# Two orders of instructions in the last steps of an attention stage: GpSimd's residual additions, VectorE's weight subtractions

## The chip, the cores and the metric

The kernel runs on all 8 cores of one Trainium2 chip. Every core does the same program on its own two of the 16 sequences; nothing is exchanged. A core has TensorE (PE in the rows: matrix products, PEld its weight loads), VectorE (DVE), ScalarE (ACT), GpSimd (POOL) and SyncE (SP, which here issues the transfers). Each engine works through its own list of instructions in order, and they wait for each other through semaphores. The metric is the device time in microseconds of the slowest core; the median of several executions counts.

## What is computed

Two transformer layers over x of shape (16, 256, 512), float32. Layer 0, with modulation vectors from the condition, 16 heads of 32:

```
ada = silu(cond) @ Wada.T + bada            # gamma1, gamma2, scale1, scale2, shift1, shift2
x = x + attn(ln(x) * (scale1 + 1) + shift1) * gamma1
h = gelu_tanh((ln(x) * (scale2 + 1) + shift2) @ Wfc1.T + bfc1)
x = x + (h @ Wfc2.T + bfc2) * gamma2
```

Here attn normalises each head's queries and keys to unit length, adds the mask, takes the softmax over 256 keys, multiplies by the values and projects by Wproj with bproj. Layer 1 is attention with 8 query heads, one key head and rotary angles, and a gated MLP, both behind a modulated RMS norm. Only the end of layer 0's attention is touched by the change.

## The kernel before

**Precision and weights.** Float32 products are made of three: every operand is kept as a high part, rounded to a format that TensorE takes fast, and a low part, the difference; `split_products` (L152) adds high by high, high by low and low by high. Weights come through a ring of nine slots: SyncE loads a piece of 128 x 1024, ScalarE copies its high part (`split_high`, L126), VectorE subtracts to get the low part (`split_low`, L131, the instruction of L134). This subtraction reads both inputs from the core's main memory.

**Tokens.** A core's 512 tokens are four tiles t of 128 rows; tiles 0 and 1 are its first sequence, 2 and 3 its second.

**Attention 0** runs in steps u. A step's unit is four heads and one half (128) of a sequence's queries, and it is handled as two "pairs" of heads, numbered n = 2u and 2u + 1 (`half_unit`, L409). One pair passes through all engines over four steps:

- TensorE makes the scores (`scores0`, L877);
- VectorE adds the mask and takes the maxima (`score_max0`, L1360, the instruction of L1367);
- ScalarE takes the exponentials and their sums (`softmax0`, L618, L623);
- VectorE inverts the sums of two pairs at once (`denominators0`, L1376, L1381), one step later;
- GpSimd multiplies the probabilities by the inverses (`even_two`, L500, L505);
- TensorE transposes the probabilities (`transposes_two`, L894, L901), another step later;
- ScalarE or VectorE copies the transposed pair out of TensorE's accumulator (`take_two`, L636 and L1390, L1394); pairs in `COPIES_ON_ACT` and all even ones go to ScalarE;
- TensorE multiplies by the values every second step (`values0`, L912, L922); ScalarE takes the high part of the result (`output_high`, L647, L650), VectorE the low part (`output_low`, L1401, L1404).

The order on each engine is written out by hand: VectorE's step is L1541 to L1577, GpSimd's L541 to L551, ScalarE's L724 to L744, TensorE's L1124 to L1137. Between these, TensorE has other work by the table `FILL0` (L167): ("out", 0) at step 12 and ("out", 1) at step 14 are the output projections of tiles 0 and 1 (`project_out`, L926), the modulation rows stand earlier, and ("h", MLP0, 0, p) at step 18 are the transposes of the normalised tiles 0 and 1 (`transposes_h`, L842, L849). After the steps come the projections of tiles 2 and 3, which begin at L930 with a bias product, and the MLP. `keep_busy` (L399, L403) puts products without a use ahead of some work by the table `BUSY`.

**The residual of tiles 0 and 1.** VectorE scales the projection by gamma1 (`scale_output`, L1407, L1413) at the step behind its fill; GpSimd adds it to x (`add_residual`, L527, L529) behind the multiplies of the steps in `ADDS0` (L189); VectorE takes the statistics of the sum (`statistics`, L1212, L1215 to L1221) at the steps in `RESIDUALS0` (L169); GpSimd takes the inverse root (`reciprocal_root`, L490, L493) behind its step 16; VectorE normalises both tiles at step 17 (`normalise`, L1228, L1231).

**Weights inside attention 0.** `A0_SPLITS` (L443) puts one piece at each of the steps 4, 5, 12, 13, 14, 15 and 17 for ScalarE, and one step later for VectorE: two of the projection, five of the MLP.

Of the kernel before, what the change touches and what calls it, by code (L numbers as in the profile page):

```python
# [158 lines left out]
def wait(eng, sem, value):  # L159
    if value > 0:  # L160
        eng.wait_ge(sem, value)
# [4 lines left out]

FILL0 = [[("k", 3)], [], [("v", 2), ("rows", 1)], [], [("v", 3)], [], [("rows", 2), ("gamma",)], [], [("turn", 2)], [("rows", 3)],  # L167
         [], [("turn", 3)], [("out", 0)], [], [("out", 1)], [], [], [], [("h", MLP0, 0, 0), ("h", MLP0, 0, 1)]]
RESIDUALS0 = {13: [("stats", 0)], 16: [("stats", 1)]}  # L169

FILL1 = [[("qa", 3)], [], [], [], [], [], [], [("out1", 0)], [("out1", 1)], [], []]
LAST0 = NJ - 2
# [8 lines left out]
def on_act(h):  # L181
    return h % 2 == 0 or h in COPIES_ON_ACT
# [3 lines left out]
    return sum(on_act(h) == act for h in range(upto))  # L186


ADDS0 = (12, 15)  # L189
STEPS0, STEPS1 = PAIRS + 3, GROUPS + 3  # L190
USES = ([(n, t) for n in "qk" for t in range(TB)]
        + [("h", 0, 1, 0), ("h", 0, 1, 1), ("v", 0), ("v", 1), ("q", 2), ("k", 2), ("t", 0), ("t", 1), ("q", 3)])
# [26 lines left out]
def two_layers(nc, io, out):  # L219
    with ExitStack() as ctx:  # L220
        def sb(name, shape, dt=F32):
            return ctx.enter_context(nc.sbuf_tensor(name + "_sb", shape, dt))
# [4 lines left out]
        stream = WeightStream(nc, ctx, sem, io)  # L227
# [55 lines left out]
        stats, mv = sb("stats", [P, TT, 6]), sb("mv", [P, TT, 2])  # L283
# [131 lines left out]
        def turned_probs(n):  # L415
            first, qc = half_unit(n)
            return (pT[:, first:first + 2, :, qc * P:(qc + 1) * P],
                    bank("p", n)[:, :].rearrange("p (j k q) -> p j k q", j=2, k=TB))
# [24 lines left out]
        A0_SPLITS = {4: proj_pieces[0], 5: proj_pieces[1]} | {(12, 13, 14, 15, 17)[i]: n for i, n in enumerate(fc1_first)}  # L443
        A1_SPLITS = {1: gated_first[0], 4: gated_first[1], 7: gated_first[2], 9: gated_first[3]}

        with nc.Block() as block:
# [38 lines left out]
            def _(pool):  # L485
# [14 lines left out]
                def even_two(n):  # L500

                    first, qc = half_unit(n)
                    pool.wait_ge(a0.rd_ready, n + 1)
                    p = prob[:, first:first + 2, qc, :]
                    pool.tensor_tensor(p, p, rd[:, first:first + 2, qc:qc + 1].to_broadcast([P, 2, L]), ALU.mult).then_inc(a0.even_ready, 1)  # L505
# [21 lines left out]
                def add_residual(t):  # L527
                    pool.wait_ge(a0.out_taken, t + 1)
                    pool.tensor_tensor(x[:, t, :], x[:, t, :], xn[:, t, :], ALU.add).then_inc(x1_ready, 1)  # L529
# [11 lines left out]
                for u in range(1, PAIRS + 1):  # L541
                    for n in range(2 * (u - 1), 2 * u):
                        even_two(n)
                    if u in ADDS0:
                        add_residual(ADDS0.index(u))
                    if u == 4:
# [632 lines left out]
            def _(dve):  # L1179
# [127 lines left out]
                def take_q(t):  # L1307
                    dve.wait_ge(q_ready, t + 1)
                    dve.wait_ge(qv_bias_loaded, 16)
                    dve.tensor_tensor(qk[:, t, 0:C], bank("q", t)[:, :], qbias, ALU.add).then_inc(q_taken, 1)  # L1310
# [5 lines left out]
                def square_sums(t):  # L1316
                    dve.wait_ge(sq_ready, t + 1)
                    dve.tensor_reduce(ss[:, t, :], square[:, :].rearrange("p (h d) -> p h d", d=D0), AX, ALU.add).then_inc(ss_ready, 1)
# [71 lines left out]
                def take_two(n):  # L1390
                    out, ps = turned_probs(n)
                    dve.wait_ge(a0.p_ready, n + 1)
                    wait(dve, a0.pv_ready, n // 4 - 1)
                    dve.tensor_copy(out, ps).then_inc(a0.p_dve, 1)  # L1394
# [146 lines left out]
                for u in range(STEPS0 + 1):  # L1541
                    if u < PAIRS:
                        score_max0(2 * u)
                        score_max0(2 * u + 1)
                    if u == 0:
                        square_sums(2)
                        take_q(3)
                    if 1 <= u <= PAIRS:
                        denominators0(2 * (u - 1))
                    if u % 2 == 0 and 2 <= u // 2 + 1 < GROUPS:  # L1550
                        heads_low(u // 2 + 1)
                    for use in FILL0[u - 1] if u else ():
                        after(use)
                    if u - 1 in A0_SPLITS:
                        stream.split_low(dve, A0_SPLITS[u - 1])
                    if 4 <= u < STEPS0 and u % 2 == 0:
                        output_low(a0, "o", u // 2 - 2)
                    if 2 <= u < PAIRS + 2 and not on_act(2 * (u - 2) + 1):
                        take_two(2 * (u - 2) + 1)
                    if u == 2:  # L1560
                        first_guess(1)
                        newton_step(1)
                        newton_step(1)
                    if u == 3:
                        newton_step(1)
                        inverse_norms(1)
                        unit_queries(2)
                    if u == 4:
                        unit_queries(3)
                    for what, t in RESIDUALS0.get(u, ()):  # L1570
                        if what == "add":
                            add_scaled(a0.out_taken, t, x1_ready)
                        else:
                            statistics(MLP0, t, x1_ready, t + 1)
                    if u == 17:
                        normalise(MLP0, 0)
                        normalise(MLP0, 1)  # L1577
# [160 lines left out]
```

## Time and profile before

| | us |
|---|---|
| median of 3 runs | 424.88 (424.01 to 425.14) |
| the profiled execution | 425.57 |
| its span on the slowest core (core 2) | 423.8 |
| spans of the other cores | 421.4 to 422.4 |
| TensorE busy | 401.1 (95%) |
| VectorE busy | 246.5 (58%) |
| ScalarE busy | 203.7 (48%) |
| GpSimd busy | 92.3 (22%) |

The span runs from the first to the last instruction of the core; the execution's time is longer by what lies around it. Busy shares are means over the whole span, in which the stages differ: attention 0 lies between about 50 and 120 us, and there VectorE and GpSimd are far busier than their means. The mean granted clock of core 2 was 0.995, that of the others 0.999 or 1.000.

### The profile page before, as it was taken

Reading aid. Unit: us, or ns where it says so; the run is one execution under the profiler, and the core shown is the slowest. Engines: PE = TensorE matmul, PEld = TensorE weight load, DVE = VectorE, ACT = ScalarE, POOL = GpSimd, SP = SyncE. Lnnn points to the kernel's source line nnn. Section 1 sums busy time; section 2 is a strip of 40 time slices with the busy share of each in tenths; the row PEclk is TensorE's granted clock in tenths of the full one; section 3 lists DMA queues with packets and bytes.
Section 4 is the critical chain, followed back from the end, with each engine's and each line's share of the span. In section 5 each row is a group of like instructions: output and inputs, shape, how many; then the busy total and the mean of one; then the engine's idle time right before and its main releaser. Section 6 shows DMA issues by size and latency. Waiting matters only on the chain.

```text
span 423.8 us, 6482 instructions; the slowest of 8 cores (421.4 to 423.8 us)
## 1 busy us (share of the span) xinstructions
PE 401.1 (95%) x2366; PEld 317.6 (75%) x2366; DVE 246.5 (58%) x584; ACT 203.7 (48%) x446; POOL 92.3 (22%) x86
## 2 busy tenths in 40 slices
PE   6799898988999999999999888989999999999997
PEld 6578675655779988888888656779888888888875
DVE  2679799897976555412777858673535324433322
ACT  2553678997755658432215778314423323323220
POOL 1012057665912600000114566400000000000000
PEclk9999999999999999999999989999999999999999
DMA  8995452670005324333033320002325133130002
GB/s 218 297 337 183 138 161 82 170 249 3 0 2 151 99 56 145 86 70 119 2 79 120 92 56 3 2 15 89 108 88 148 49 101 109 43 97 2 1 0 99
DMA packets 10847, 40.99 MB, mean 97 GB/s; under 512 B 1208, under 2 KB 1336, under 8 KB 9664
## 3 DMA queue, kind: packets, MB, share of 16 engines
q1 hardware_dynamic: 10816, 40.58, 32.4%
q8 instruction: 19, 0.31, 0.3%
q14 instruction: 12, 0.10, 0.1%
HBM read 39.52 MB, written 1.06 MB: 96 GB/s over the span
## 4 chain that ended last, share of the span: by engine, by line
PE 68%; DVE 8%; ACT 6%; issue 4%; POOL 2%; ACTq 0%; POOLq 0%; DVEq 0%
PE psF L154 12%; PE psF L156 12%; PE psF L155 12%; PE psS L154 8%; PE psS L156 8%; PE psS L155 8%; PE psF L1045 2%; ACT prob_sb L632 2%; ACT prob_sb L623 2%; PE psS L1034 1%; POOL prob_sb L505 1%; DVE prob_sb L1367 1%; PE psF L901 1%; PE psF L824 1%; POOL x_sb L529 1%
## 5 line engine op out<-in xcount | busy, mean ns | idle before, releaser
L155 PE MATMUL psF<-hl_sb,ring_high 128*128 128x512 f32 (+1 forms) x200 | 73.5, 367 | 0.0
L156 PE MATMUL psF<-hh_sb,ring_low 128*128 128x512 f32 (+1 forms) x200 | 73.4, 367 | 0.0
L154 PE MATMUL psF<-hh_sb,ring_high 128*128 128x512 f32 (+1 forms) x200 | 73.4, 367 | 0.0
L134 DVE TENSOR_TENSOR ring_low<-ring_raw,ring_high 128x1024 fp32r<-128x1024 f32 (+1 forms) x53 | 66.0, 1258 | 10.1 <-ACT ring_high L129 10.1
L129 ACT ACTIVATE ring_high<-ring_raw 128x1024 fp32r<-128x1024 f32 (+1 forms) x53 | 54.5, 1041 | 5.6 <-DMA ring_raw<-qkvT 5.2
L154 PE MATMUL psS<-ring_high,uh 128*128 128x512 f32 x112 | 44.5, 398 | 0.2 <-DVE ring_low L134 0.2
L156 PE MATMUL psS<-ring_high,ul 128*128 128x512 f32 x112 | 44.3, 396 | 0.0
L155 PE MATMUL psS<-ring_low,uh 128*128 128x512 f32 x112 | 44.3, 396 | 0.0
L505 POOL TENSOR_TENSOR prob_sb<-prob_sb,rd_sb 128x512 f32<-128x512 f32 x32 | 37.9, 1207 | 26.1 <-DVE rd_sb L1381 26.1
L154 PE MATMUL psF<-ring_high,hh_sb 128*128 128x512 f32 (+1 forms) x104 | 40.4, 389 | 2.9 <-DVE ring_low L134 1.4
L155 PEld LDWEIGHTS psF<-hl_sb,ring_high 128*128 128x128 f32 x200 | 37.5, 188 | 7.2
L154 PEld LDWEIGHTS psF<-hh_sb,ring_high 128*128 128x128 f32 x200 | 37.5, 188 | 7.0
L156 PEld LDWEIGHTS psF<-hh_sb,ring_low 128*128 128x128 f32 x200 | 37.5, 188 | 6.9
L1434 DVE TENSOR_TENSOR act<-psF,gate 128x512 f32<-128x512 f32 x14 | 9.7, 694 | 56.7 <-PE psF L156 56.7
L493 POOL TENSOR_TENSOR rstd_sb<-var_sb,minus_half_sb 128x1 f32<-128x1 f32 x16 | 11.4, 713 | 129.5 <-DVE var_sb L1226 92.0
L156 PE MATMUL psF<-ring_high,hl_sb 128*128 128x512 f32 (+1 forms) x104 | 39.2, 377 | 0.0
L155 PE MATMUL psF<-ring_low,hh_sb 128*128 128x512 f32 (+1 forms) x104 | 39.2, 377 | 0.0
L623 ACT ACTIVATE prob_sb<-prob_sb,nmax_sb 128x256 f32<-128x256 f32 x64 | 31.8, 502 | 8.5 <-DVE nmax_sb L1367 8.4
L681 ACT ACTIVATE act<-psF,small_sb 128x256 f32<-128x256 f32 (+1 forms) x22 | 12.5, 568 | 42.4 <-PE psF L156 41.9
L694 ACT ACTIVATE uh<-act 128x512 fp32r<-128x512 f32 x16 | 10.1, 631 | 45.2 <-DVE act L1434 45.2
L154 PEld LDWEIGHTS psF<-ring_high,hh_sb 128*128 128x128 f32 x104 | 19.6, 188 | 8.9 <-DVE ring_low L134 2.1
L154 PEld LDWEIGHTS psS<-ring_high,uh 128*128 128x128 f32 x112 | 21.0, 188 | 5.6 <-DVE ring_low L134 0.7
(173 smaller groups left out, 718.4 us busy)
## 6 DMA issues: line engine op xcount, KB each, us to landing
ring_section<-WadaT SPq DMA_DIRECT2D x4, 1024.0 KB, 17.9
ring_raw<-fc1T SPq DMA_DIRECT2D x8, 512.0 KB, 8.1
ring_raw<-fc2T SPq DMA_DIRECT2D x8, 512.0 KB, 5.6
ring_raw<-gateT SPq DMA_DIRECT2D x8, 512.0 KB, 3.9
ring_raw<-upT SPq DMA_DIRECT2D x8, 512.0 KB, 3.8
ring_raw<-downT SPq DMA_DIRECT2D x8, 512.0 KB, 3.6
ring_raw<-qkvT SPq DMA_DIRECT2D x6, 512.0 KB, 16.6
ring_section<-firstT SPq DMA_DIRECT2D x2, 1024.0 KB, 9.3
```

The lines of the kernel that those rows point to most:

```text
L129: act.activation(self.high[n % RING][:, 0:width], self.raw[n % RING][:, 0:width], ACT.Copy).then_inc(self.high_ready, 1)
L134: dve.tensor_tensor(self.low[n % RING][:, 0:width], self.raw[n % RING][:, 0:width], self.high[n % RING][:, 0:width].bitcast(F32), ALU.subt ...
L154: pe.matmul(out, stat[0], mov[0], start=first, stop=False)
L155: pe.matmul(out, stat[0], mov[1], start=False, stop=False)
L156: return pe.matmul(out, stat[1], mov[0], start=False, stop=last)
L493: pool.tensor_tensor(rstd[:, t:t + 1], var[:, t:t + 1], minus_half[:, 0:1], ALU.pow).then_inc(rstd_ready, 1)
L505: pool.tensor_tensor(p, p, rd[:, first:first + 2, qc:qc + 1].to_broadcast([P, 2, L]), ALU.mult).then_inc(a0.even_ready, 1)
L623: ins = act.activation(prob[:, slot, qc, :], prob[:, slot, qc, :], ACT.Exp, scale=-1.0, bias=nmax[:, slot, qc:qc + 1], accum_out=den[:, sl ...
L632: ins = act.activation(prob[:, h % SLOTS, qc, :], ps[:, qc, :], ACT.Exp, bias=nmax[:, h % SLOTS, qc:qc + 1], accum_out=den[:, h % SLOTS, q ...
L681: act.activation(act32[:, n % 2, own], unit_bank(n), ACT.Gelu_apprx_tanh, bias=b1[:, j:j + 1]).then_inc(m0.act_ready, 1)
L694: act.activation(m.parts[j % len(m.parts)][0], act32[:, j % 2, :], ACT.Copy).then_inc(m.uh_ready, 1)
L1434: dve.tensor_tensor(act32[:, j % 2, :], hidden_bank("up", j), gate[:, j % 2, :], ALU.mult).then_inc(m1.act_ready, 1)
```

## The change

Two tables and one place in VectorE's step are altered; no instruction is added or taken away, and TensorE, ScalarE and SyncE keep their order.

```diff
-RESIDUALS0 = {13: [("stats", 0)], 16: [("stats", 1)]}
+RESIDUALS0 = {14: [("stats", 0)], 17: [("stats", 1)]}
...
-ADDS0 = (12, 15)
+ADDS0 = (13, 16)
...
                     for use in FILL0[u - 1] if u else ():
                         after(use)
-                    if u - 1 in A0_SPLITS:
-                        stream.split_low(dve, A0_SPLITS[u - 1])
                     if 4 <= u < STEPS0 and u % 2 == 0:
                         output_low(a0, "o", u // 2 - 2)
                     if 2 <= u < PAIRS + 2 and not on_act(2 * (u - 2) + 1):
                         take_two(2 * (u - 2) + 1)
+                    if u - 1 in A0_SPLITS:
+                        stream.split_low(dve, A0_SPLITS[u - 1])
```

VectorE at step 13 (L1413 is the scaled output of tile 0, L1394 the copy of pair 23, L134 a weight subtraction, L1215 to L1221 the statistics of tile 0; what follows is step 14):

```order
 L1381 RECIPROCAL rd_sb<-den_sb 128x4
 L1413 TENSOR_TENSOR xn_sb<-psF,gamma_sb 128x512
+L1394 COPY pT_sb<-psF 128x4x128
 L134 TENSOR_TENSOR ring_low_65<-ring_raw_74,ring_high_56 128x1024
-L1394 COPY pT_sb<-psF 128x4x128
-L1215 BN_STATS stats_sb<-x_sb 128x6
-L1217 MEMSET spacer_sb 128x1
-L1218 BN_AGGR mv_sb<-stats_sb 128x2
-L1221 TENSOR_SCALAR var_sb<-mv_sb 128x1
```

The copy stands ahead of the subtraction, and the statistics have left the step.

VectorE at the end of step 14 (L1404 is the low output part, L1394 the copy of pair 25):

```order
+L1381 RECIPROCAL rd_sb<-den_sb 128x4
+L1404 TENSOR_TENSOR hl_sb<-psF,hh_sb 128x256
+L1394 COPY pT_sb<-psF 128x4x128
 L134 TENSOR_TENSOR ring_low_66<-ring_raw_75,ring_high_57 128x1024
-L1404 TENSOR_TENSOR hl_sb<-psF,hh_sb 128x256
-L1394 COPY pT_sb<-psF 128x4x128
+L1215 BN_STATS stats_sb<-x_sb 128x6
+L1217 MEMSET spacer_sb 128x1
+L1218 BN_AGGR mv_sb<-stats_sb 128x2
+L1221 TENSOR_SCALAR var_sb<-mv_sb 128x1
```

The low output part and the copy stand ahead of the subtraction, and the statistics of tile 0 behind it. Step 6 has the same swap of low output part and subtraction, steps 15, 16 and 18 the like; at step 5 nothing stands between the two places. The statistics of tile 1 keep their place in VectorE's list, as nothing stands between the ends of steps 16 and 17.

GpSimd from step 5 on (L505 are the multiplies, two a step; L529 the additions of tiles 0 and 1, L493 the inverse roots):

```order
 L498 TENSOR_TENSOR qk<-qk,step_sb 128x512 x2
-L505 TENSOR_TENSOR prob_sb<-prob_sb,rd_sb 128x2x256 x16
+L505 TENSOR_TENSOR prob_sb<-prob_sb,rd_sb 128x2x256 x18
 L529 TENSOR_TENSOR x_sb<-x_sb,xn_sb 128x512
 L505 TENSOR_TENSOR prob_sb<-prob_sb,rd_sb 128x2x256 x6
 L529 TENSOR_TENSOR x_sb<-x_sb,xn_sb 128x512
-L505 TENSOR_TENSOR prob_sb<-prob_sb,rd_sb 128x2x256 x2
 L493 TENSOR_TENSOR rstd_sb<-var_sb,minus_half_sb 128x1 x4
```

Two multiplies, of pairs 24 and 25, go ahead of the first addition, and those of pairs 30 and 31, the last ones, ahead of the second.

## Rows read from the trace of the kernel before

**Rows 1.** Waits of TensorE from 120 us on: total us, times, longest; nine groups.

```profile
PE psS L1034 <- ACT prob_sb L632: 1.4, 3, 0.5
...
PE psS L154 <- DVE hl_sb L1254: 0.2, 1, 0.2
```

**Rows 2.** Timeline of TensorE: start us, us, engine, line, operation [idle before, releaser].

```profile
99.84 1.04 PE L901 MATMUL psF<-small_sb,prob_sb 128*128 128x128 f32 x8
...
102.61 1.07 PE L922 MATMUL psF<-pT_sb,v_sb 128*32 128x256 f32 x16 [1.18 <-DVE pT_sb L1394]
104.14 0.63 PE L901 MATMUL psF<-small_sb,prob_sb 128*128 128x128 f32 x4 [0.45 <-POOL prob_sb L505]
...
112.35 1.07 PE L922 MATMUL psF<-pT_sb,v_sb 128*32 128x256 f32 x16
...
119.04 1.09 PE L849 MATMUL psF<-small_sb,xn_sb 128*128 128x128 f32 x8
...
120.53 0.50 PE L154 MATMUL psF<-ring_high,hh_sb 128*128 128x512 f32 x1 [0.17 <-DVE hl_sb L1404]
```

**Rows 3.** Timeline of VectorE, steps 13 to 17, same columns.

```profile
100.04 0.69 DVE L1413 TENSOR_TENSOR xn_sb<-psF,gamma_sb 128x512 f32<-128x512 f32 x1 [1.64 <-PE psF L156]
100.65 1.22 DVE L134 TENSOR_TENSOR ring_low<-ring_raw,ring_high 128x1024 fp32r<-128x1024 f32 x1
101.78 0.69 DVE L1394 COPY pT_sb<-psF 128x512 f32<-128x512 f32 x1
103.03 0.69 DVE L1215 BATCH_NORM_STATS2 stats_sb<-x_sb 128x6 f32<-128x512 f32 x1 [0.56 <-POOL x_sb L529]
...
104.13 0.42 DVE L1367 CUSTOM_DVE_ANT_0 prob_sb<-psS,mask_sb 128x256 f32<-128x256 f32 x1
...
105.61 1.19 DVE L134 TENSOR_TENSOR ring_low<-ring_raw,ring_high 128x1024 fp32r<-128x1024 f32 x1
...
107.66 0.42 DVE L1367 CUSTOM_DVE_ANT_0 prob_sb<-psS,mask_sb 128x256 f32<-128x256 f32 x1
...
112.48 2.16 DVE L134 TENSOR_TENSOR ring_low<-ring_raw,ring_high 128x1024 fp32r<-128x1024 f32 x1 [0.36 <-ACT ring_high L129]
...
117.08 1.16 DVE L1231 TENSOR_SCALAR xn_sb<-x_sb,mv_sb,rstd_sb 128x512 f32<-128x512 f32 x2 [0.50 <-POOL rstd_sb L493]
```

**Rows 4.** Timeline of GpSimd, the same stretch.

```profile
100.81 2.18 POOL L529 TENSOR_TENSOR x_sb<-x_sb,xn_sb 128x512 f32<-128x512 f32 x1 [4.33 <-DVE xn_sb L1413]
102.96 2.03 POOL L505 TENSOR_TENSOR prob_sb<-prob_sb,rd_sb 128x512 f32<-128x512 f32 x2
105.77 2.93 POOL L505 TENSOR_TENSOR prob_sb<-prob_sb,rd_sb 128x512 f32<-128x512 f32 x2 [0.78 <-DVE rd_sb L1381]
...
112.28 1.27 POOL L529 TENSOR_TENSOR x_sb<-x_sb,xn_sb 128x512 f32<-128x512 f32 x1
113.52 3.02 POOL L505 TENSOR_TENSOR prob_sb<-prob_sb,rd_sb 128x512 f32<-128x512 f32 x2
116.50 1.16 POOL L493 TENSOR_TENSOR rstd_sb<-var_sb,minus_half_sb 128x1 f32<-128x1 f32 x2
```

**Rows 5.** Timeline of ScalarE at step 14: first exponential, then the high output part.

```profile
104.94 0.51 ACT L623 ACTIVATE prob_sb<-prob_sb,nmax_sb 128x256 f32<-128x256 f32 x1 [2.92 <-DVE nmax_sb L1367]
...
105.94 0.36 ACT L650 ACTIVATE hh_sb<-psF 128x256 fp32r<-128x256 f32 x1
```

**Rows 6.** Timeline of VectorE, ScalarE and TensorE around steps 6 and 7.

```profile
74.35 1.76 DVE L134 TENSOR_TENSOR ring_low<-ring_raw,ring_high 128x1024 fp32r<-128x1024 f32 x1 [0.16 <-ACT ring_high L129]
...
76.37 0.41 DVE L1367 CUSTOM_DVE_ANT_0 prob_sb<-psS,mask_sb 128x256 f32<-128x256 f32 x1
...
79.56 0.69 DVE L1394 COPY pT_sb<-psF 128x512 f32<-128x512 f32 x1 [0.28 <-PE psF L901]
...
75.19 0.39 ACT L650 ACTIVATE hh_sb<-psF 128x256 fp32r<-128x256 f32 x1
...
80.60 1.07 PE L922 MATMUL psF<-pT_sb,v_sb 128*32 128x256 f32 x16
```

## The prediction

> **What bounds the kernel now.** Read first who waits for TensorE and for whom TensorE waits. From 120 us to the end its waits are nine short groups, from 1.4 down to 0.2 us in total [rows 1]; nearly all of the last 300 us is TensorE's own work in a fixed order, and those waits are on work that TensorE itself fed. So a delay of TensorE near 120 us goes to the end one for one, and so does a gain. What the change moves lies ahead of that, in the last steps of attention 0. The second view is TensorE's timeline there [rows 2]: it waits 1.18 us for VectorE's copy of pair 23 before the values at 102.61, then 0.45 us for GpSimd at 104.14, has no wait at 112.35, transposes the first normalised half at 119.04, and begins the weight products of tile 2 at 120.53, 0.17 us late. The third is VectorE's and GpSimd's timelines side by side [rows 3, 4].
>
> Two readings of these set the arithmetic. **One port.** A weight subtraction takes 1.22 us at 100.65 but 2.16 us at 112.48, where GpSimd's addition (112.28 to 113.52, so 1.24 us) was running: it ended 1.12 us after that addition's end, and GpSimd's next multiply, recorded at 113.52, came after it [rows 3, 4]. The addition at 100.81 took 2.18 us for the same reason the other way round. So a subtraction and a GpSimd operation go one after the other, a waiting VectorE goes ahead of GpSimd's next one, and two multiplies alone take 2.03 us, 1.01 each. Copies and statistics don't collide: the statistics at 103.03 took 0.69 us beside a multiply. **VectorE's step.** Two pairs' maxima and the reciprocal take 1.48 us (104.13 to 105.61); GpSimd's first multiply starts 0.16 us after that point (105.77). A scaled output or a copy takes 0.61 us of VectorE, a subtraction 1.13, statistics 1.10 up to the next maximum (103.03 to 104.13). The subtraction, the low output part and the copy of step 14 take 2.05 (105.61 to 107.66), so the low part takes 0.31 [rows 3, 4].
>
> **The change part by part**, worked forward from the scaled output at 100.04 us, which waits for TensorE alone. Nothing is added or removed: no instruction, no transfer; only VectorE's and GpSimd's queues are reordered.
>
> *Step 13.* The copy of pair 23 now comes ahead of the subtraction: its transposes (99.84, 1.04 long) end at 100.88, so it runs 100.92 to 101.60 instead of from 101.78, and TensorE's values start 0.14 behind it, near 101.75 instead of 102.61: 0.86 us gained. GpSimd does the multiplies of pairs 24 and 25 before its addition, so the 0.45 us wait at 104.14 and its sister go too. The subtraction is asked for at 101.53; the addition, 100.81 to 102.05, holds the port; it ends at 102.05 + 1.12 = 103.17. VectorE no longer waits for the addition's statistics here, so step 14's maxima start at 103.09 instead of 104.13: 1.04 us gained.
>
> *Step 14.* Maxima and reciprocal to 104.57. Next is now the low output part, which needs ScalarE's high part. ScalarE starts its softmax 0.81 us after the maxima began, the high part 1.00 later and for 0.36 [rows 5]: 103.09 + 0.81 + 1.00 + 0.36 = 105.26. Before, the subtraction that began at 105.61 covered this (high part ready at 106.30); now VectorE stands idle 0.7 us. Low part and copy to 105.27 + 0.92 = 106.2; the subtraction then finds GpSimd's multiplies (104.73 to 106.75) and waits 0.5, ending near 107.85. Then the statistics of tile 0, 1.10. Step 15's maxima start at **108.87 instead of 107.66**: of the sum 1.10 + 0.7 + 0.5 - 1.04 = 1.2 to 1.3 us lost, the three additions are what the step took over, and the gain of step 13 is gone.
>
> *Steps 15 and 16.* Reciprocal to 110.35, GpSimd's multiplies of pairs 28 and 29 from 110.51 to 112.53. The scaled output of tile 1 and the copy of pair 27 run to 111.57, where the subtraction is asked for 0.06 us after GpSimd took its second multiply (at 111.51): it ends at 112.53 + 1.12 = 113.65, and the reciprocal of pairs 30 and 31 stands behind it. GpSimd: 113.82 to 115.84. TensorE's values at 112.35 stay about there, as ScalarE's copy ahead of them waits for two softmaxes, 108.87 + 0.81 + 2.00 = 111.7; so the copy of pair 29 is done by 115.1 and the next subtraction waits for the port to 115.84, ends at 116.96. Only then comes the second addition, to 118.1; it ended at 113.52 before. If the 0.06 us go the other way, or the addition goes first at 115.84, the same seven port holders stand in another order and the end stays within 0.2.
>
> *Step 17.* Now on the path: statistics 1.10 (119.2), GpSimd's root 0.58 (half of 1.16, 116.50), the second normalisation 0.58 (half of 1.16, 117.08), the step to TensorE 0.15: **120.6 instead of 119.04**, 1.56 us [rows 2 to 4]. The low output part that follows the normalisations ends near 120.9, before TensorE has done its eight transposes and bias product, so the wait of 0.17 at 120.53 and the break in the pipeline it made go: 1.3 us left. The gain that pairs 30 and 31 leave GpSimd 0.7 us earlier (115.84, before 116.54) buys nothing: TensorE then waits some 2 us for the normalised tiles.
>
> *The Trainium skill here.* "Perfetto Trace Analysis", section "GPSIMD Engine Instruction", advises timing GpSimd by the spacing of starts rather than by reported spans. By spans (1.27 for the addition, 1.03 and more for a multiply) the chain would end about 0.2 us later; the rows agree with the spacing, since 1.24 is where the next record starts.
>
> *Step 6* (the same swap with the projection's second piece). Before, the subtraction ran 74.35 to 76.11 while ScalarE's high part, 75.19 to 75.58, came out; now VectorE waits for that part, then subtracts: 75.61 + 0.31 to 75.93, 76.0 + 1.13 to 77.1, and step 7's maxima start at 77.1 instead of 76.37 [rows 6]. The copy at 79.56 had 0.28 us of slack ahead; it slips about 0.36 and ends at 80.6, and TensorE's values, at 80.60 without a wait, need it 0.14 earlier: 0.14 us lost, between 0 and 0.4. At step 5 nothing stands between the two places; at step 18 the subtraction is for a weight piece not used before tile 3 is done: nothing.
>
> **Sum**: 1.3 + 0.14 = 1.4 us longer. The profiled execution took 425.57 us (span 423.8 and 1.8 around it) and would take 427.0; on the median of 424.88 that is **426.3 us**, slower by 0.33%.
>
> **Rivals.** (1) *Step 14 covers itself*: ScalarE's high part is there in time or the port is free, so step 15 starts no later than 107.66. For it: VectorE idled only 0.56 us there before (at 103.03). Against: the 0.81 + 1.36 of [rows 5] against 1.48 of maxima leave nothing to cover it. Then the port's chain starts 1.2 us earlier, the addition ends at 116.9 and TensorE's transposes start at 119.35; with the 0.17 gone that is level, 424.9 to 425.1 with step 6. It decides at one point: whether the maxima of step 15 start before 107.7. With one of the two waits gone it is 425.6. Both are no change. (2) *The gain of step 13 stays* to 120 us: TensorE's waits of 1.18, 0.45 and 0.17 [rows 2] shrink or go and no new one comes: 1.0 to 1.8 off, 423.1 to 423.9, say 423.4. Against it: statistics, root and normalisation of tile 1 now can't start before the last multiply. (3) *Two ends late*: the port is handed over less well than at 112.48, each subtraction after a multiply costing 0.2 to 0.3 more over four of them: 427.2. "SBUF — State Buffer" of the Trainium skill, section "Who interferes with whom", says that whichever starts first keeps the shared port for its whole instruction; the trace agrees (2.16 against 1.22).
>
> **How the numbers follow.** Forecast with its own spread (425.8 to 426.9) 0.60; rival 1 in both its forms 0.27; rival 2 0.05; rival 3 0.08. The range 424.6 to 427.2 leaves out rival 2 and the tails. A change under 0.3% (1.3 us) can't be told from none here; the forecast lies just beyond it, so a quarter of its chance falls to "within". Slower by over 0.3%: 0.45 + 0.08 = 0.53; within: 0.15 + 0.27 = 0.42; faster: 0.05, rival 2.
>
> **What would show it.** In the changed trace: TensorE's wait before the values of step 14 shrinks from 1.18 to about 0.3 and the waits on GpSimd's multiplies at pairs 24 and 25 are gone; VectorE idles about 0.7 us before the low output part of step 14, released by ScalarE; its maxima of step 15 start about 8.8 us after the scaled output of tile 0 (7.6 before); the second addition ends 18.1 us after it (13.5); TensorE waits about 2 us for a normalised tile before its transposes (no wait now). I am wrong if step 15's maxima start no later than before, if that last wait is under 1 us, or if TensorE's granted clock falls in that wait, which would add to the loss.

## The result and the profile after

The changed kernel took 427.99 us (median of 4 executions, 426.9 to 428.17), the kernel before on the same chip 424.97 (4, 424.01 to 425.14): ratio 1.0065, interval 1.0047 to 1.0083, so 3.0 us slower. The forecast was 426.3 with a range to 427.2. The sign was right, the size was less than half of what came, and the time lies outside the range. Here and below, times, ratios and counts leave out executions in the chip's slower state, in which cores of one die show a lower mean clock (down to 0.81) and the time is some per cent longer. The profiled execution took 428.17 us. Its cores differ among themselves:

```profile
core 0: 424.3 us, clock 0.996
core 1: 424.1 us, clock 0.996
core 2: 422.8 us, clock 1.000
core 3: 422.9 us, clock 1.000
core 4: 423.1 us, clock 1.000
core 5: 426.4 us, clock 0.991
core 6: 425.7 us, clock 0.995
core 7: 423.4 us, clock 0.999
```

This is the span and the mean granted clock of each core. Before, seven of eight lay at 421.4 to 422.4 us. Now the four cores at 0.999 or 1.000 need 422.8 to 423.4, about 1 us more, and the other four 424.1 to 426.4. So there are two losses: one that every core has, and one that only some have, together with a lower clock. Core 5 sets the time. Its TensorE timeline (start, duration, line [idle before, releaser]):

```profile
96.55 0.50 PE L930 MATMUL psF<-bias_parts_sb,ones_sb 128*128 128x512 f32 x1
...
101.59 1.07 PE L922 MATMUL psF<-pT_sb,v_sb 128*32 128x256 f32 x16 [0.32 <-DVE pT_sb L1394]
104.46 0.39 PE L890 MATMUL psS<-qkT_high 32*128 32x256 f32 x4 [0.78 <-DVE nmax_sb L1367]
112.17 1.07 PE L922 MATMUL psF<-pT_sb,v_sb 128*32 128x256 f32 x16 [0.98 <-ACT pT_sb L640]
120.61 1.06 PE L849 MATMUL psF<-small_sb,xn_sb 128*128 128x128 f32 x8 [2.36 <-DVE xn_sb L1231]
...
122.00 0.63 PE L155 MATMUL psF<-ring_low,hh_sb 128*128 128x512 f32 x1
122.43 0.63 PE L156 MATMUL psF<-ring_high,hl_sb 128*128 128x512 f32 x1
...
125.40 0.39 PE L154 MATMUL psF<-ring_high,hh_sb 128*128 128x512 f32 x1
125.62 0.40 PE L155 MATMUL psF<-ring_low,hh_sb 128*128 128x512 f32 x1
...
126.09 0.40 PE L930 MATMUL psF<-bias_parts_sb,ones_sb 128*128 128x512 f32 x1
```

Against [rows 2]: the wait of 1.18 us before step 14's values is 0.32, the wait for GpSimd's multiply at 104.14 is gone, and a new one of 2.36 us stands before the transposes of the normalised tiles, which had none. The waits of 0.78 us for step 14's maxima (104.46) and of 0.98 us for ScalarE's copy (112.17) are new too. Behind the long wait the weight products start 0.43 us apart (122.00, 122.43) until 125.40, then 0.22 to 0.24. Core 2 waits 2.37 us at the same place and keeps 0.23 throughout:

```profile
96.27 0.50 PE L930 MATMUL psF<-bias_parts_sb,ones_sb 128*128 128x512 f32 x1
...
120.15 1.06 PE L849 MATMUL psF<-small_sb,xn_sb 128*128 128x128 f32 x8 [2.37 <-DVE xn_sb L1231]
...
124.08 0.40 PE L930 MATMUL psF<-bias_parts_sb,ones_sb 128*128 128x512 f32 x1
```

The windows of core 5 show the cause (us, busy time of each engine with its instructions, and, third from the end, the granted clock; the fourth line, from a later stage, is used below):

```profile
122.00:124.00 2.00, 2.00 (x6) 1.61 (x5) 1.01 (x2) 0.92 (x2) 0.00 (x0) 0.50 0.00 0
124.00:126.00 2.00, 2.00 (x7) 1.54 (x7) 1.28 (x3) 1.36 (x2) 0.00 (x0) 0.66 0.00 0
126.00:128.00 2.00, 2.00 (x11) 1.60 (x10) 1.65 (x3) 0.76 (x2) 0.00 (x0) 1.00 0.00 0
...
248.00:252.00 4.00, 4.00 (x20) 2.10 (x20) 0.87 (x3) 1.84 (x7) 2.93 (x3) 0.57 0.13 52
```

0.50 is the lower of TensorE's two levels, 1.2 GHz. PE is "busy" all the time there, but with 6 instructions in 2 us instead of 11. Cores 0, 1 and 6 show the same fall between 119 and 126 us (0.72, 0.71 and 0.64 over 122 to 126). Its price: from tile 0's bias product (the first line) to tile 3's (the last) it is 29.54 us on core 5 and 27.81 on core 2. Of these 1.73 us, 0.18 were there before the fall, as the transposes stand 24.06 and 23.88 us behind tile 0's bias product. Core 7, with its transposes at 24.07 and no fall, needs 28.00. So it is **about 1.55 us for one fall** at this place. Core 6 is 425.7 us long with one fall because it ran late from the start: its tile 0's bias product is at 97.67, the others' between 96.00 and 96.63.

VectorE and GpSimd on core 5, against [rows 3, 4]:

```profile
99.88 0.69 DVE L1413 TENSOR_TENSOR xn_sb<-psF,gamma_sb 128x512 f32<-128x512 f32 x1 [1.64 <-PE psF L156]
...
102.94 0.41 DVE L1367 CUSTOM_DVE_ANT_0 prob_sb<-psS,mask_sb 128x256 f32<-128x256 f32 x1
...
105.14 0.42 DVE L1404 TENSOR_TENSOR hl_sb<-psF,hh_sb 128x256 fp32r<-128x256 f32 x1 [0.64 <-ACT hh_sb L650]
...
106.08 1.62 DVE L134 TENSOR_TENSOR ring_low<-ring_raw,ring_high 128x1024 fp32r<-128x1024 f32 x1
107.62 0.68 DVE L1215 BATCH_NORM_STATS2 stats_sb<-x_sb 128x6 f32<-128x512 f32 x1
...
108.70 0.42 DVE L1367 CUSTOM_DVE_ANT_0 prob_sb<-psS,mask_sb 128x256 f32<-128x256 f32 x1
...
114.92 1.84 DVE L134 TENSOR_TENSOR ring_low<-ring_raw,ring_high 128x1024 fp32r<-128x1024 f32 x1
117.92 0.69 DVE L1215 BATCH_NORM_STATS2 stats_sb<-x_sb 128x6 f32<-128x512 f32 x1 [1.17 <-POOL x_sb L529]
```

```profile
113.64 2.04 POOL L505 TENSOR_TENSOR prob_sb<-prob_sb,rd_sb 128x512 f32<-128x512 f32 x2 [1.25 <-DVE rd_sb L1381]
115.63 2.26 POOL L529 TENSOR_TENSOR x_sb<-x_sb,xn_sb 128x512 f32<-128x512 f32 x1
```

Step 14's maxima start 3.06 us after the scaled output (4.09 before), step 15's 8.82 (7.62 before), and the second addition ends 18.01 after it (117.89; 13.5 before). The addition's 2.26 us are half a wait for the port: the subtraction of step 16 ends at 116.76 (114.92 + 1.84). Step 14's low part finds VectorE idle for 0.64 us, and subtraction and statistics (106.08, 107.62) stand behind it. The statistics of tile 1 wait for the addition, and the transposes stand 2.72 us behind its end. Cores 5 and 7 alone are like this. On the other six the subtraction of step 15 took the port ahead of the second multiply (on core 2 at 111.10, for 1.21 us; on core 5 at 111.36, for 2.10), and the second addition ends 17.82 us after the scaled output (core 2).

### The profile page after: what moved, and what is told of

Its sections match the earlier page's. It is cut to its first block, busy times and chain, and to the rows that moved or that the text cites. A ratio compares the mean times of both kernels' runs of the same rounds, so it can differ in the third digit from the quotient of the medians.

```text
span 426.4 us, 6482 instructions; the slowest of 8 cores (422.8 to 426.4 us)
## 1 busy us (share of the span) xinstructions
PE 402.0 (94%) x2366; PEld 318.6 (75%) x2366; DVE 247.4 (58%) x584; ACT 203.6 (48%) x446; POOL 88.8 (21%) x86
## 4 chain that ended last, share of the span: by engine, by line
PE 68%; DVE 8%; ACT 7%; issue 4%; POOL 1%; ACTq 0%; POOLq 0%; DVEq 0%
PE psF L154 12%; PE psF L155 12%; PE psF L156 12%; PE psS L154 8%; PE psS L155 8%; PE psS L156 8%; ACT prob_sb L623 2%; PE psF L1045 2%; ACT prob_sb L632 2%; PE psS L1034 1%; DVE ring_low L134 1%; PE psF L901 1%; DVE prob_sb L1367 1%; PE psF L849 1%; PE psF L824 1%
## 5 line engine op out<-in xcount | busy, mean ns | idle before, releaser
L134 DVE TENSOR_TENSOR ring_low<-ring_raw,ring_high 128x1024 fp32r<-128x1024 f32 (+1 forms) x53 | 66.9, 1274 | 8.5 <-ACT ring_high L129 8.4
L505 POOL TENSOR_TENSOR prob_sb<-prob_sb,rd_sb 128x512 f32<-128x512 f32 x32 | 34.1, 1088 | 35.5 <-DVE rd_sb L1381 35.5
L493 POOL TENSOR_TENSOR rstd_sb<-var_sb,minus_half_sb 128x1 f32<-128x1 f32 x16 | 11.5, 722 | 130.2 <-DVE var_sb L1226 91.9
L1429 DVE TENSOR_TENSOR ul<-act,uh 128x256 fp32r<-128x256 f32 (+1 forms) x18 | 9.5, 525 | 27.6 <-ACT uh L684 27.6
```

The costliest lines, as they stand in the source:

```text
L134: dve.tensor_tensor(self.low[n % RING][:, 0:width], self.raw[n % RING][:, 0:width], self.high[n % RING][:, 0:width].bitcast(F32), ALU.subt ...
L493: pool.tensor_tensor(rstd[:, t:t + 1], var[:, t:t + 1], minus_half[:, 0:1], ALU.pow).then_inc(rstd_ready, 1)
L1429: dve.tensor_tensor(low[:, own], act32[:, n % 2, own], high[:, own].bitcast(F32), ALU.subtract).then_inc(m0.ul_ready, 1)
```

## Counting the falls

The mean clock of a core, which every execution lists, also counts its falls: 0.998 or more is none, 0.995 or 0.996 one, 0.992 or 0.991 two (core 5 above had one at 122 us and one at 248), and no core lies between 0.996 and 0.998. It doesn't say where they are: in the traces most stand behind waits named here, but core 3 of e_odd and core 6 of e_no_swap have theirs between 10 and 20 us, and core 5 of e_v2 between 30 and 40. So each kernel's loss can be taken apart: what the *order* costs is read from the cores without a fall ("undisturbed" below), what the *clock* costs from how often the slowest core has one. Over all executions compared (the last but one column counts cores; one of e_splits_only, at 0.987, had three falls):

| kernel | executions | cores without a fall, of all | their median span | cores with two falls or more | ratio to before |
|---|---|---|---|---|---|
| before | 88 | 581 of 704 | 422.1 | 8 | 1 |
| changed | 4 | 14 of 32 | 423.15 | 3 | 1.0065 |
| e_busy | 9 | 63 of 72 | 423.3 | 0 | 1.0032 |
| e_wait | 6 | 19 of 48 | 424.2 | 6 | 1.0076 |
| e_wait_short | 10 | 67 of 80 | 422.4 | 0 | 1.0002 |
| e_splits_only | 10 | 18 of 80 | 422.9 | 10 | 1.0043 |
| e_residuals_only | 10 | 73 of 80 | 421.5 | 1 | 0.9987 |
| e_odd | 11 | 74 of 88 | 422.6 | 0 | 1.0015 |
| e_not14 | 11 | 41 of 88 | 422.2 | 4 | 1.0032 |
| e_add_early | 7 | 33 of 56 | 423.0 | 6 | 1.0057 |
| e_v2 | 11 | 82 of 88 | 421.2 | 0 | 0.9975 |
| e_no_swap | 9 | 59 of 72 | 420.9 | 1 | 0.9970 |
| e_no_swap_r | 6 | 48 of 48 | 420.85 | 0 | 0.9952 |
| e_before_r | 12 | 89 of 96 | 422.0 | 0 | 0.9984 |

The kernel before already has a fall on 123 of 704 cores, in the profiled execution on core 2 in a later stage (attention 1's second half, 0.67 between 244 and 248 us, behind a wait of 1.11 us):

```profile
243.40 1.06 PE L1023 MATMUL psF<-small_sb,rot 128*128 128x128 f32 x8 [1.11 <-POOL rot L534]
```

```profile
244.00:248.00 4.00, 3.61 (x19) 2.12 (x19) 2.22 (x5) 2.91 (x11) 3.93 (x4) 0.67 0.50 134
```

In 57 of 88 executions its slowest core is one with a fall; that is in its 425 us. The change costs 1.05 us of order on every core and lets 18 of 32 cores fall, so that in 3 of 4 executions one core falls twice. The slowest core was some 1.1 us above the undisturbed ones before (424.97, less 1.8 around the span, against 422.1) and is 3.05 above them now (426.2 against 423.15). Order 1.05 and, by this count, clock 1.95 make the 3.0; e_busy below gives 1.6 for the clock.

## The experiments

All edits are small. Where a subtraction is put back ahead of the copies at some steps, the place is chosen by a set `LATE0` of the steps at which it stays behind them, as in the change:

```diff
+                    if u - 1 in A0_SPLITS and u not in LATE0:
+                        stream.split_low(dve, A0_SPLITS[u - 1])
                     if 4 <= u < STEPS0 and u % 2 == 0:
                         output_low(a0, "o", u // 2 - 2)
                     if 2 <= u < PAIRS + 2 and not on_act(2 * (u - 2) + 1):
                         take_two(2 * (u - 2) + 1)
-                    if u - 1 in A0_SPLITS:
+                    if u - 1 in A0_SPLITS and u in LATE0:
```

`LATE0 = (5, 6, 13, 14, 15, 16, 18)` is the change, `()` the kernel before. The first theory (A) was: order as forecast, and the rest is the clock's fall behind the long wait of TensorE. The rival (B): the falls have nothing to do with that wait, as before they also came in a later stage, and the wait costs its delay alone.

**e_busy: the wait filled with products without a use**, all else as in the change.

```diff
-        ("o", 6): 5, ("o", 7): 3, ("p", 26): 4, ("p", 30): 3}
+        ("o", 6): 5, ("o", 7): 3, ("h", 1, 0, 0): 10, ("p", 26): 4, ("p", 30): 3}
```

> The changed kernel, plus ten products without a use (20 matrix instructions, about 2.2 us) in TensorE's list just ahead of the transposes of normalised tiles 0 and 1, in the place where it waited 2.36 us. Theory A (the added 3.0 us are 1.2 us of later order and 1.6 us of a granted clock that falls behind that wait): the order still costs its 1.2 us, the granted clock stays at 1.00 between 119 and 126 us on all cores, 426.0 to 426.4 us. Theory B (the falls of the clock have nothing to do with the wait, as before they also came in a later stage): some cores fall as before, 427.5 to 428.3 us.

Measured 426.55 us, ratio 1.0032 (1.0016 to 1.0048), +1.4 us instead of +3.0, as theory A had it. On core 3:

```profile
118.64 2.50 PE L403 MATMUL psF<-silu_sb 128*128 128x128 f32 x20
121.08 1.06 PE L849 MATMUL psF<-small_sb,xn_sb 128*128 128x128 f32 x8
```

The transposes are as late as in the change, but no core falls between 112 and 130 us. Undisturbed cores need 423.3, like the change's. So most of the loss beyond 1.2 us is the clock, and work without a use takes it away.

**e_wait: the kernel before with such a wait**, by six statistics of VectorE that nobody reads ahead of the normalisations.

```diff
                     if u == 17:
+                        for i in range(6):
+                            dve.bn_stats(unused[:, i, :], x[:, 0, :])
                         normalise(MLP0, 0)
```

> The kernel before, in its own order, with six statistics instructions without a use ahead of the two normalisations of step 17, so that TensorE waits about 2.5 us for the normalised tiles as in the changed kernel. Theory A: 2.3 to 2.5 us of delay, and granted clocks between 0.5 and 0.85 behind it on some cores, so 425.0 + 2.4 + 1.6 = 428.5 to 429.3 us. Theory B: the delay alone, 427.2 to 427.5 us, all cores at 1.00 there.

Measured 428.78, ratio 1.0076 (1.0054 to 1.0099), +3.2, as theory A had it. The transposes on core 0, and the window behind:

```profile
122.05 1.61 PE L849 MATMUL psF<-small_sb,xn_sb 128*128 128x128 f32 x8 [2.08 <-DVE xn_sb L1231]
```

```profile
122.00:126.00 4.00, 3.95 (x15) 3.46 (x16) 2.81 (x5) 1.65 (x3) 0.00 (x0) 0.57 0.00 0
```

Five of eight cores fall right there, and the undisturbed cores are 2.1 us longer, as the wait is. The order of the change isn't needed for the fall; a wait of 2.08 us of TensorE does it, behind waits of 0.47 and 0.43 that the kernel before has there too.

**e_wait_short: three statistics instead of six.**

> The kernel before with three useless statistics of VectorE (about 1.1 us of it) ahead of the normalisations, so that TensorE waits some 0.7 to 1.0 us for the first normalised half; six of them made a wait of 2.08 us and cost 3.2 us. Theory A (a wait of about 2 us lets the granted clock fall behind it, a short one doesn't): clock 1.00 from 112 to 130 us on every core, 0.7 to 1.0 us slower than before. Rival B (any wait ahead of the transposes starts the fall): clock under 0.9 on some cores from 119 to 126 us and 2 us or more slower. Rival C (half the work, half the loss, whatever the clock): 1.6 us slower.

Measured 425.64, ratio 1.0002 (0.9988 to 1.0015). The wait came out at 0.30 us, not 0.7 to 1.0: three statistics fewer took 1.78 us off the wait, so six take 3.56, and 1.5 of that was slack of the normalisations that I had not counted. No fall there, and no loss that can be told from none, but as a test of a wait of middle length it failed; e_odd below has one.

**e_splits_only: the subtractions moved as in the change, additions and statistics as before** (`ADDS0 = (12, 15)`, `RESIDUALS0` at 13 and 16).

> Only VectorE's subtractions moved behind its copies; additions and statistics stand as before. By the same arithmetic as the prediction: step 14 starts as before, since the statistics of tile 0 stay in step 13; its idle time before the low output part and the wait for the port delay step 15 by 1.2 us; the second addition stands ahead of the last multiplies, so pairs 30 and 31 come 1.4 us later, TensorE's waits are spread and none is over 1.7 us. 426.0 to 426.4 us without a fall of the clock. If the residual move carries the loss, 424.9 to 425.2 us.

Measured 427.15, ratio 1.0043 (1.0023 to 1.0063), +1.8, where +1.0 to +1.4 without a fall was expected. This half of the change loses most of it by itself. Undisturbed cores are 0.8 longer, and 62 of 80 cores fall. On core 0 a bunch of waits precedes the fall, 0.32 us before the values at 102.33 and these two:

```profile
104.80 0.63 PE L901 MATMUL psF<-small_sb,prob_sb 128*128 128x128 f32 x4 [1.40 <-POOL prob_sb L505]
105.80 0.63 PE L901 MATMUL psF<-small_sb,prob_sb 128*128 128x128 f32 x4 [0.37 <-POOL prob_sb L505]
```

```profile
104.00:108.00 4.00, 2.83 (x22) 2.16 (x23) 3.28 (x18) 2.42 (x10) 3.24 (x4) 0.81 0.00 0
108.00:112.00 4.00, 4.00 (x17) 3.21 (x16) 3.25 (x13) 3.09 (x9) 1.36 (x2) 0.76 0.00 0
```

So one wait of about 2 us isn't needed either. A fall here costs less than behind the transposes: tile 3's bias product stands 27.98 us behind tile 0's on core 0, and 27.50 on cores 1 and 5, which had none. Those two wait 0.62 and some 1.4 us for the last pairs instead, core 0 only 1.10 for the normalised tiles.

**e_residuals_only: additions and statistics moved, subtractions as before** (`LATE0 = ()`).

> Only the additions and their statistics one step later; the subtractions stand before the low output parts and copies. By the arithmetic: step 14 starts 1.7 us earlier, the subtraction covers ScalarE's high part, step 15 starts 0.7 us earlier, the second addition ends near 116.0 on the scale of the profile before, the normalised tiles come 0.6 us earlier than before with TensorE waiting about 1 us for them, no fall of the clock: 423.9 to 424.5 us. If the residual move carries the loss (addition behind the last multiplies on the path): 426 to 428 us.

Measured 424.32, ratio 0.9987 (0.9971 to 1.0003), within the expectation; the interval reaches no change. Undisturbed cores are 0.6 us *shorter*: this half gains, though its end sets a wait of 1.37 us before the transposes.

**e_odd: the swap at steps 13 and 15 only**, residuals as in the change (`LATE0 = (13, 15)`), and **e_not14: the swap at all steps but 14** (`LATE0 = (5, 6, 13, 15, 16, 18)`).

> The change with its swap at steps 13 and 15 only; at steps 6, 14, 16 and 18 the subtraction stands ahead of the low output part and the copies as in the kernel before. Additions and statistics one step later, as in the change. Theory A (the loss is the low output part of step 14 that nothing covers, and the additions' chain behind it): step 15's maxima about 7.6 to 8.0 us after the scaled output of tile 0 (8.82 in the change), TensorE's wait before the transposes 1.0 to 1.4 us, no fall of the granted clock; within 0.5 us of the kernel before. Rival B (the residuals' delay is what costs): 2 us or more slower, as the change, with the wait before the transposes over 2 us.

> The change with its swap undone at step 14 alone, where the low output part had nothing to cover it. Theory A (that step is what makes the wait before the transposes long): step 15's maxima 1.0 to 1.2 us earlier than in the change, TensorE's wait before the transposes 1.2 to 1.5 us instead of 2.36, granted clock 1.00 from 112 to 130 us on every core; 0.3 to 0.8 us slower than before (ratio 1.0007 to 1.002). Rival B (the swaps at steps 15 and 16 and the late addition make it): wait over 2 us, clock under 0.9 on some cores at 119 to 126 us, 2 to 3 us slower.

e_odd measured 425.88, ratio 1.0015 (1.0002 to 1.0028), +0.6 where at most 0.5 was expected; e_not14 426.35, ratio 1.0032 (1.0020 to 1.0045). In both step 15's maxima start 7.68 us after the scaled output, against 8.82 in the change. So leaving the low output part of step 14 uncovered costs 1.14 us there; the forecast had 1.2. But in e_not14 TensorE's wait before the transposes did not shrink: e_odd's on core 0, then e_not14's on core 2 with the window there:

```profile
115.18 0.65 PE L901 MATMUL psF<-small_sb,prob_sb 128*128 128x128 f32 x4 [0.57 <-POOL prob_sb L505]
116.27 0.63 PE L901 MATMUL psF<-small_sb,prob_sb 128*128 128x128 f32 x4 [0.44 <-POOL prob_sb L505]
120.07 1.06 PE L849 MATMUL psF<-small_sb,xn_sb 128*128 128x128 f32 x8 [1.37 <-DVE xn_sb L1231]
```

```profile
119.28 1.35 PE L849 MATMUL psF<-small_sb,xn_sb 128*128 128x128 f32 x8 [2.35 <-DVE xn_sb L1231]
```

```profile
119.00:122.00 3.00, 2.72 (x12) 2.46 (x13) 1.94 (x4) 1.65 (x3) 0.00 (x0) 0.65 0.00 0
```

Theory A's expectation for e_not14 was wrong in the wait, in the clock and in the time (+1.4 us, not 0.3 to 0.8). The transposes start 22.8 and 22.9 us after tile 0's bias product in the two, as the addition behind the last multiplies ends at the same time within 0.1 us. With the subtraction of step 16 ahead of the multiplies TensorE waits 0.57, 0.44 and 1.37; with it behind them the multiplies are early and TensorE waits 0.34 and then nearly all of it at once, 2.35. Undisturbed cores say e_not14 is the better by 0.4 us (422.2 against 422.6), yet its ratio is the higher by 0.0017, 0.7 us (the intervals overlap), as 47 of 88 of its cores fall and only 14 of 88 of e_odd's, as few as before the change. **Nearly the same lateness in one piece costs the clock; in these three pieces it didn't.**

**e_add_early: the change with the second addition back at step 15** (`ADDS0 = (13, 15)`).

> The change with its second residual addition at step 15 instead of 16 (ahead of the multiplies of pairs 30 and 31, as in the kernel before); all subtractions behind the copies, statistics as in the change. The lateness then shows at two places, at TensorE's values of pair 31 and before the transposes, instead of one wait of 2.36 us. Theory A (order costs 1.2 us, the rest is the clock behind the one long wait): 1.1 to 1.4 us slower than before, no wait over 2 us, granted clock 1.00 from 112 to 130 us. Rival B (the waits add up for the clock, wherever they stand): 2.5 to 3 us slower, granted clock under 0.9 on some cores behind the waits.

Measured 428.17, ratio 1.0057 (1.0034 to 1.0080), +2.4. Theory A failed here. Undisturbed cores are 0.9 us longer, as it said, but 23 of 56 cores fall, and in the trace no wait there is over 1.42 us. Core 1, 1.00 us before the values at 112.14 and then:

```profile
115.72 0.66 PE L901 MATMUL psF<-small_sb,prob_sb 128*128 128x128 f32 x4 [0.81 <-POOL prob_sb L505]
117.80 0.63 PE L901 MATMUL psF<-small_sb,prob_sb 128*128 128x128 f32 x4 [1.42 <-POOL prob_sb L505]
```

```profile
119.00:122.00 3.00, 3.00 (x23) 1.51 (x23) 0.45 (x2) 1.39 (x3) 0.00 (x0) 0.52 0.02 5
```

So the theory in its first form, one wait of about 2 us, is too narrow: waits standing close together do it as well. Which spacing is still harmless these runs don't settle: 0.57, 0.44 and 1.37 in e_odd were, 1.00, 0.81 and 1.42 here were not.

**e_v2: a version meant to be faster than both**, the swap at step 13 only, the addition of tile 0 a step later than before, both statistics at step 16. The edit is shown against the change.

```diff
-RESIDUALS0 = {14: [("stats", 0)], 17: [("stats", 1)]}
+RESIDUALS0 = {16: [("stats", 0), ("stats", 1)]}
-ADDS0 = (13, 16)
+ADDS0, LATE0 = (13, 15), (13,)
```

> The swap at step 13 alone, where TensorE waited 1.18 us for VectorE's copy; at step 14 and later the subtraction stays ahead of the copies, and both additions go before the tile-1 statistics of step 16 (additions at 13 and 15). Theory A (the swap at step 14 uncovers the low output part and puts the additions' chain ahead of the transposes; the swap at step 13 is a gain by itself): values of step 14 start some 0.86 us earlier, step 14's low part is covered by the subtraction, TensorE's wait before the transposes stays under 1 us, granted clock 1.00 from 112 to 130 us on every core; 0.5 to 1.0 us faster than before (ratio 0.9976 to 0.9988). Rival B (every swap of subtraction and copy costs, by the port): 0.3 us or more slower, with maxima of step 15 later than in the kernel before.

**e_no_swap: the same without the swap at step 13** (`LATE0 = ()`).

> Every subtraction stays ahead of the copies, as in the kernel before; only the additions go one step later for tile 0 (step 13) and stay at step 15 for tile 1, with both tiles' statistics at step 16. Against the version with the swap at step 13 (0.25% faster than before) it tells whether that swap pays. Theory A2 (the swap at 13 gives TensorE its values 0.86 us earlier but starts step 14's maxima 0.7 us later, by the port, so it is worth nothing; the gain comes from the statistics and the addition alone): step 14's maxima 5.7 us after out0's bias product (6.4 with the swap), out1's bias product 8.5 us after it in both, multiplies of pairs 30 and 31 done some 0.4 us earlier; 1.0 to 1.5 us faster than before (ratio 0.9965 to 0.9976). Rival B (the swap at step 13 is where the gain of that version is): no more than 0.6 us faster than before, ratio 0.9985 or more.

e_v2 measured 423.99, ratio 0.9975 (0.9960 to 0.9990); e_no_swap 423.93 against 425.10 for the kernel before beside it, ratio 0.9970 (0.9958 to 0.9983). Undisturbed cores: 421.2 and 420.9, both shorter than before. VectorE of e_v2, then of e_no_swap (scaled output, step 14's first maxima):

```profile
100.83 0.69 DVE L1413 TENSOR_TENSOR xn_sb<-psF,gamma_sb 128x512 f32<-128x512 f32 x1 [1.64 <-PE psF L156]
...
103.90 0.41 DVE L1367 CUSTOM_DVE_ANT_0 prob_sb<-psS,mask_sb 128x256 f32<-128x256 f32 x1
```

```profile
99.40 0.69 DVE L1413 TENSOR_TENSOR xn_sb<-psF,gamma_sb 128x512 f32<-128x512 f32 x1 [1.64 <-PE psF L156]
...
101.75 0.42 DVE L1367 CUSTOM_DVE_ANT_0 prob_sb<-psS,mask_sb 128x256 f32<-128x256 f32 x1
```

3.07 against 2.35 us: with the swap the subtraction finds the addition on the port and takes 1.65 instead of 1.22, so the maxima come 0.7 later. TensorE gets its values 0.86 earlier with the swap and then waits 0.78 for those maxima; tile 1's bias product stands 8.5 us behind tile 0's in both, 9.5 before. The swap at step 13 is worth nothing, against theory A for e_v2; the gain comes with the addition and the statistics that moved. These two were not tried apart.

**e_no_swap_r and e_before_r: four products without a use** ahead of the later stage's wait, on e_no_swap and on the kernel before. There TensorE waits 1.11 us for GpSimd's rotated queries (L1023).

```diff
-        ("o", 6): 5, ("o", 7): 3, ("p", 26): 4, ("p", 30): 3}
+        ("o", 6): 5, ("o", 7): 3, ("r", 1, 0): 4, ("p", 26): 4, ("p", 30): 3}
```

> The version without swaps plus four useless products (1.0 us) ahead of the first transposes of the rotated queries of attention 1's second half, where TensorE waits 1.11 us for GpSimd; the granted clock fell there, or up to 16 us behind it, on one or a few cores of most executions of the kernel before, of this version too, and the slowest core is then that one (median span of cores with the fall 1.4 us longer). Theory A (that wait begins the fall): hardly a core under 0.998 mean clock, slowest core 421.3 or so; a further 0.8 to 1.3 us faster than the version without them, 1.9 to 2.4 us faster than the kernel before (ratio 0.9943 to 0.9956). Rival B (the fall there comes from the string of short waits of 0.46 us behind it, or has no tie to waits): as many cores with the fall, ratio 0.997 again.

> The kernel before with the same four useless products and nothing else, to tell the products' worth from that of the order. Theory A (the wait they fill begins the fall of the late stage): spans of undisturbed cores unchanged (422.1), hardly any core with a fall, 0.8 to 1.3 us faster than before (ratio 0.997 to 0.998). Rival B (the fall is not tied to that wait): ratio 1.000.

e_no_swap_r measured **423.14, ratio 0.9952 (0.9936 to 0.9967)**, 2.3 us faster than the kernel before beside it (425.39) as expected, and the fastest version here: not one of 48 cores falls. e_before_r measured 424.69, ratio 0.9984 (0.9973 to 0.9995), 0.7 us faster, a little less than the 0.8 to 1.3 expected. The later fall is in neither trace, and hardly in the counts (the slowest core of e_before_r had a fall in 1 of 12 executions, against 57 of 88 before); 7 of its 96 cores still fall. In the profiled execution two do, between 103 and 108 us, behind the waits of 1.18 and 0.45 us of [rows 2]. So of the 2.3 us some 1.3 are the order's (e_no_swap) and 0.7 the products' (e_before_r); the rest is within the intervals.

## Why the prediction was wrong

*What held.* The arithmetic of the queues came out nearly to the tenth on core 5. Values of step 14: a wait of 0.32 us (forecast 0.3). Idle of VectorE before step 14's low part: 0.64 (0.7). Step 15's maxima 8.82 us after the scaled output (8.83). End of the second addition 18.01 (18.1); six cores took the other order of subtraction and multiply at step 15 that the prediction allowed for, and end it 0.19 earlier, within its 0.2. The wait before the transposes 2.36 ("some 2 us"). The transposes start 1.72 us later against tile 0's bias product on core 5 (24.06; 22.34 before) and 1.54 on core 2 (23.88), forecast 1.56. That this is so near is in part luck: the terms of step 17 as written end at 120.5, not 120.6, and the stretch from the addition's end to the transposes, 2.41 us by these terms, took 2.72. On core 2 0.47 instead of 0.26 was given back before tile 3's bias product, and the step 6 swap cost 0.12 (forecast 0.14, by a slip of 0.36 where the 77.1 as written gives 0.45). So the order came to 1.05 us on undisturbed cores, where the forecast had 1.4. Rival 1, that step 14 covers itself, fell at the point that it named: step 15's maxima start 8.82 us after the scaled output, not 7.62 or less. Rivals 2 and 3 have nothing for them: no gain stays, and the port was handed over as forecast (the second addition ends 1.13 us behind the subtraction that held the port, where the subtraction of 112.48 ended 1.12 behind the addition).

*What failed* is the last sentence of step 17: "TensorE then waits some 2 us for the normalised tiles." It was priced as a delay only, in the 1.3 us. The granted clock also falls to 1.2 GHz behind this wait, at about 1.55 us a fall, on four of the eight cores of the trace; over all executions 18 of 32 cores have a fall. The prediction named this among the things that would make it wrong, as a thing that "would add to the loss", and gave it neither a size nor a chance, so that neither the sum nor the range held it. e_busy shows the size (with the wait filled, +1.4 of +3.0 is left), e_wait that such a wait in the kernel before makes falls too. The profile before had a warning in it: its slowest core alone stood at 0.995 and was 1.4 us longer than the next, and the prediction did not ask in which stage it lost that. [rows 1] ranks waits by their total; a fall is no wait and stands in no such list.

*A second, smaller one.* "Step 13" counted 0.86 us gained for TensorE by the swap, beside 1.04 us for step 14's maxima. The 1.04 was right (3.06 us behind the scaled output, 4.09 before), but it comes with the moved statistics and addition, which alone make it 1.74 (2.35 in e_no_swap); the swap takes 0.7 us from that and buys TensorE nothing, as tile 1's bias product stands 8.5 us behind tile 0's with it (e_v2) and without it (e_no_swap, e_residuals_only).

*How the parts add.* Residuals alone -0.6 us on undisturbed cores, subtractions alone +0.8, both +1.05: not the sum of 0.2. The rows suggest why, with no run for it alone: in the change the late addition queues behind the late subtraction of step 16 (2.26 us; 1.27 before).

## What to carry to other kernels

Where a change makes the busiest engine wait in a new place, price the wait twice: as a delay, and as the clock behind it. Read the granted clock core by core and in windows, since the slowest of eight counts and a fall on one in two cores is then nearly a certainty. A wait that can't be removed can be filled with work without a use, if that ends in time: ten products saved 1.6 us here, and four in a wait that was there all along saved 0.7. And split a change in its halves before judging it: one half here was no loss, and on undisturbed cores a gain.

## What was unexpected in the hardware

The fall is not the same on all cores that do the same work. With a wait of 2.36 or 2.37 us everywhere, cores 0, 1, 5 and 6 fell in the profiled execution and 2, 3, 4 and 7 kept 1.00; between 119 and 122 us cores 0 and 1 are already low (0.81 and 0.82), core 5 hardly (0.99). "TensorE: Matmul & The Clock Gate" of the Trainium skill, section "What's actually happening", says that the clock's gate follows how busy TensorE has been and that its watch runs free, not aligned with the kernel's start. The rows fit both: the fall comes behind idle time, and on some of the cores with the same wait and not on others. That cores differ for this reason no run here shows. What spread of waits is safe stays open, as told at e_add_early.
